# Two state-space layers and an expert layer in one kernel: expert blocks straight behind the scans, gates carried in the rows, first tile's chain ahead of tile 1 and the expert weights

## The chip, the cores and the metric

The kernel runs on one core of one Trainium2 chip. A core has TensorE (PE in the profile: matmuls, with the loading of their weights shown as PEld), VectorE (DVE), ScalarE (ACT), GpSimd (POOL) and SyncE (SP, which here only issues transfers). The metric is the device time of one execution in microseconds (us). Before the change it was 742.68 us, the median of 3 runs (739.88 to 743.37).

## The reference

Sixteen sequences of audio samples are cut into 249 overlapping patches of 64 samples each, so there are 3984 tokens, and each is embedded into 128 channels:

```python
h = tok(x, W, pos)                        # patches @ W.T + pos
h = h + attn(layernorm(h))                # 2 layers of a selective state-space scan
h = h + moe(layernorm(h))                 # top 2 of 8 experts
# attn, per layer:  dt = softplus(y @ Wdt + bdt); B = y @ WB + bB; C = y @ WC + bC
#   a = exp(dt * A);  b = dt * y * B;  state_t = a_t * state_(t-1) + b_t    (128 channels x 16 states)
#   y = relu(sum_n(state * C) + D * y) @ Wlin + blin ;   at the end y @ Wdec + bdec
# moe:  p = softmax(x @ Wr + br); the best two experts e get the gates p_e
#   out = sum over the two of  p_e * (relu(x @ W1_e + b1_e) @ W2_e + b2_e)
```

## The kernel before

**Scans.** The sequences go in 8 tiles of two (498 tokens). A tile and a layer make a *slot*, 16 in all, numbered 0 to 15. A slot has 16 groups (`i` in the code) of 128 rows (8 channels by 16 states). For a group, SP reads the step sizes from memory into `spreadt`, ACT makes `decay` (L673), PE spreads dt*y (L1339) into PSUM, DVE multiplies by B (L958, "drive") and runs the scan (L979). POOL multiplies two groups at once by C (L459, `hc_all`), and PE sums over the states (`sum_states`, L1238). There are four state buffers: scan `i` waits until POOL has done group `i - 4`.

The rest of a layer (projections, layer norm, the routing) is put between the groups of later slots. `place()` is the table that says behind which group each step stands, and the five engines read the same table. The last line of slots is written apart: slot 13 is layer 0 of tile 7, slot 14 is layer 1 of tile 6 and must also turn slot 13's result into the inputs of slot 15, which is layer 1 of tile 7.

**Start.** Tile 0 is loaded first, then on SP the constants, all expert weights (`w_up` 2.1 MB, `w_down` 2.6 MB), ten parameters and the filling of spare rows. The other 14 sequences (`rows`, "tiles 1 to 7" below) are loaded from POOL's queue. PE works on tile 0 up to the dt projection, then waits for those rows and embeds tile 1, and goes on with tile 0's B and C.

**Routing.** For each tile DVE picks two experts per token by some 20 small operations (`route_op`, numbers 0 to 21) and gives every token a seat in its expert's queue. POOL scatters the rows into `queue` in device memory (L438): 8 indirect transfers a tile, 4 for each of the two choices. A row is 128 channels and one number, the place of its result.

**Blocks.** The queues are cut into 70 *blocks* of 128 rows. A table made on DVE (`table_op`, `set_table`) tells where each block starts and which expert it has; the first 36 blocks (`EARLY`) hold rows of tiles 0 to 5 alone, so they need neither of the last two tiles. For a block SP loads the rows (`xg`, 4 buffers); PE transposes them (L1403), ACT copies the transpose (L741) and the expert's weights (L756), PE does `up` (4 matmuls, L1409), ACT and DVE do the relu (L746, L1084), PE does `down` (4 matmuls, L1419), DVE adds the bias (`finish`, L1093) into `ysb`, of which there are 2 buffers. POOL copies the block's offsets (L481, `goes_now`) and scatters the results into device memory (L486); in the loop there is one more tiny operation (L485, `held`). Behind the scans, and before the first block, stand the rest of tile 6's routing, the table, and the end of tile 7 up to its layer norm; tile 7's routing stands beside blocks 0 to 8, its scatters on POOL beside blocks 10 to 25.

**End.** When all results are stored, both choices of each tile are read back (`yb`), multiplied by their gates and added to the residual: six tiles on DVE (8 operations of 128 x 128 each, L1159), two on POOL (L508 to L512). ACT issues the 8 output transfers.

## Time and profile before

| | |
|---|---|
| median of 3 runs | 742.68 us |
| the profiled execution: its time, its span | 742.0 us, 740.2 us |
| PE, DVE, POOL, ACT busy | 73%, 78%, 67%, 55% |
| first scan starts, last scan ends | 40.65 us, 529.50 us |
| last store of results has landed | 713.49 us |

The span is the time from the first to the last instruction; the kernel's own time is 1.8 us above it. The stages follow one another: a start of 41 us, scans to 529.5, a gap without blocks to about 553, blocks to 713.5, and the end. A row of the timeline has the start, the duration (from the first to the last of a merged group), the engine, the line, the operation, output<-input and the count; in brackets stands how long the engine was idle before it, and what ended that.

### The profile page before, as it was taken

The numbers are of one execution on the slowest core, as the hardware profiler recorded it, in microseconds if no ns is written. First come the engines' busy times: TensorE is split into PE (matmuls) and PEld (weight loads), VectorE is DVE, ScalarE is ACT, GpSimd is POOL, SyncE is SP. The second block draws the span as 40 slices with busy tenths as digits, with TensorE's granted clock in tenths as the row PEclk, the third lists the DMA queues.
The fourth block names the chain that finished last, engine by engine and source line by source line (L and its number), as shares of the span: only waits on it lengthen the run. The fifth ranks groups of instructions, "written<-read, shape, count | busy, mean of one in ns | idle before, by whom it ended". The sixth has DMA issues, their size and how long they took to land. (4 is left out here: it accounts for less than half of the span.)

```text
span 740.2 us, 12608 instructions
## 1 busy us (share of the span) xinstructions
PE 536.9 (73%) x2610; PEld 287.6 (39%) x2611; DVE 577.4 (78%) x1148; ACT 404.0 (55%) x816; POOL 493.7 (67%) x424
## 2 busy tenths in 40 slices
PE   5466854987888678687687777658569977999920
PEld 3121221323233223223222322212249966999910
DVE  3188999899999999999999999598835433444438
ACT  3163754766566666576476554545346644666600
POOL 0037667566598789879869958586855566667653
PEclk8575986898877898797799767868779999999975
DMA  8876674865866748568486485448022222222245
GB/s 235 212 192 147 166 180 113 233 155 125 205 148 180 182 119 234 130 169 207 110 218 170 134 213 153 110 109 207 19 47 60 68 70 70 67 63 58 63 147 198
DMA packets 70608, 105.25 MB, mean 142 GB/s; under 512 B 13865, under 2 KB 64910, under 8 KB 70320
## 3 DMA queue, kind: packets, MB, share of 16 engines
q1 hardware_dynamic: 60368, 91.15, 49.1%
q0 software_dynamic: 7584, 9.18, 4.3%
q10 hardware_dynamic: 2624, 4.58, 1.8%
q8 instruction: 10, 0.16, 0.1%
q14 instruction: 22, 0.18, 0.1%
HBM read 81.15 MB, written 15.98 MB: 131 GB/s over the span
## 5 line engine op out<-in xcount | busy, mean ns | idle before, releaser
L459 POOL TENSOR_TENSOR hc_all<-state_all,C 128x996 f32<-128x996 f32 x128 | 272.1, 2127 | 147.1 <-DVE state_all L979 107.0
L979 DVE TENSOR_TENSOR_SCAN state_all<-decay,psum 128x498 f32<-128x498 f32 x256 | 300.6, 1177 | 2.3 <-ACT decay L673 1.9
L673 ACT ACTIVATE decay<-spreadt,acol 128x496 f32<-128x496 f32 x256 | 178.9, 705 | 126.5 <-DMA spreadt<-steps 81.2
L1339 PE MATMUL psum<-S_dx,spreadr 128*128 128x498 f32 x256 | 164.2, 656 | 94.1 <-DVE state_all L979 47.5
L958 DVE TENSOR_TENSOR psum<-psum,B 128x498 f32<-128x498 f32 x256 | 168.6, 663 | 23.9 <-PE psum L1339 23.1
L1339 PEld LDWEIGHTS psum<-S_dx,spreadr 128*128 128x128 f32 x256 | 56.3, 224 | 237.6 <-DVE state_all L979 138.9
L486 POOL DMA_INDIRECT results<-hT,goes_now x70 | 69.4, 992 | 47.1 <-issue 25.8
L1238 PE MATMUL psum<-hc_all,gath 128*32 128x498 f32 x512 | 89.3, 781 | 14.1 <-POOL hc_all L459 13.9
L438 POOL DMA_INDIRECT queue<-staged,seats x64 | 83.1, 1299 | 24.4 <-issue 12.8
L1419 PE MATMUL psum<-moe_all,hc_all 128*128 x560 | 77.9, 283 | 10.2 <-DVE hc_all L1084 9.9
L1093 DVE TENSOR_TENSOR hT<-psum,moe_all 128x128 f32<-128x128 f32 x70 | 20.4, 292 | 79.2 <-DMA results<-hT,goes_now 74.5
L1409 PE MATMUL psum<-hT,hc_all 128*128 128x128 f32 x560 | 76.3, 280 | 0.7 <-ACT hT L741 0.7
L1419 PEld LDWEIGHTS psum<-moe_all,hc_all 128*128 128x128 f32 x560 | 68.8, 194 | 15.4 <-issue 14.5
L1409 PEld LDWEIGHTS psum<-hT,hc_all 128*128 128x128 f32 x560 | 70.1, 196 | 2.0 <-issue 1.0
L756 ACT COPY hc_all<-moe_all 128x516 f32 x70 | 43.5, 622 | 49.3 <-DVE hc_all L1084 46.2
L1084 DVE TENSOR_SCALAR hc_all<-psum,hc_all 128x128 f32<-128x128 f32 x140 | 42.3, 343 | 6.5 <-PE psum L1409 3.6
L746 ACT ACTIVATE hc_all<-psum,hc_all 128x128 f32<-128x128 f32 x140 | 44.1, 370 | 0.9 <-PE psum L1409 0.9
L1197 PE MATMUL psum<-Y,wdt 128*128 128x498 f32 x32 | 28.4, 986 | 7.5 <-DVE Y L839 6.4
L1238 PEld LDWEIGHTS psum<-hc_all,gath 128*32 128x32 f32 x512 | 11.6, 124 | 51.6 <-POOL hc_all L459 31.5
L1255 PE MATMUL psum<-wr,xn 128*128 128x8 f32 x64 | 16.0, 378 | 12.6 <-DVE xn L870 12.6
L741 ACT COPY hT<-psum 128x128 f32<-128x128 f32 x70 | 18.3, 262 | 10.1 <-PE psum L1403 9.5
L1229 PE MATMUL psum<-Y,dskip 128*32 128x498 f32 x128 | 22.9, 797 | 0.4 <-ACT act_y L584 0.4
(177 smaller groups left out, 615.7 us busy)
## 6 DMA issues: line engine op xcount, KB each, us to landing
spreadt<-steps SPq DMA_DIRECT2D x256, 249.0 KB, 5.3
xg<-queue SPq DMA_DIRECT2D x70, 64.5 KB, 1.9
steps<-dt SPq DMA_DIRECT2D x16, 249.0 KB, 2.6
S_dx<-dx_lo SPq DMA_DIRECT2D x32, 124.5 KB, 2.3
S_dx<-dx_hi SPq DMA_DIRECT2D x30, 124.5 KB, 2.3
moe_all<-w_down SPq DMA_DIRECT2D x1, 2560.0 KB, 22.2
moe_all<-w_up SPq DMA_DIRECT2D x1, 2064.0 KB, 12.5
moe_all<-results SPq DMA_DIRECT2D x8, 256.0 KB, 6.5
```

What stands on the lines that cost most here:

```text
L438: nc.gpsimd.indirect_dma_start(out=queue, out_offset=bass.IndirectOffsetOnAxis(ap=seats[0:n, j, k:k + 1], axis=0), in_=staged[0:n, j, k, : ...
L459: nc.gpsimd.tensor_tensor(hc_all[:, (i % 8) * TOK:(i % 8 + 2) * TOK].rearrange("p (g n) -> p g n", g=2), state_all[:, i % 4:i % 4 + 2, :], ...
L486: nc.gpsimd.indirect_dma_start(out=results, out_offset=bass.IndirectOffsetOnAxis(ap=goes_now[b][:], axis=0), in_=ysb[b][:], in_offset=None ...
L673: nc.scalar.activation(decay[i % 4][:, :, 1:LENGTH], spreadt[i % AHEAD][:, :, 1:LENGTH], ACT.Exp, scale=acol[:, layer, group(i):group(i) + ...
L746: ins = nc.scalar.activation(hid[b][:, f, :], up_out(b, f), ACT.Relu, bias=up_w[b][:, HIDDEN + f:HIDDEN + f + 1])
L756: nc.scalar.copy(up_w[b][:], up_all[:, bass.ds(e, 1), :].rearrange("p e n -> p (e n)")).then_inc(up_copied, 1)
L958: nc.vector.tensor_tensor(bank(DX + i % 4), bank(DX + i % 4), B[par][:], ALU.mult).then_inc(b_done, 1)
L979: nc.vector.tensor_tensor_scan(state[i % 4], decay[i % 4][:].rearrange("p b t -> p (b t)"), bank(DX + i % 4), 0.0, ALU.mult, ALU.add).then ...
L1238: ins = nc.tensor.matmul(psum[32 * quad:32 * quad + 32, NSUM * BANK:NSUM * BANK + TOK], gath[:, group(i) % 4, :], hc[i % 8][:], start=Fals ...
L1339: nc.tensor.matmul(bank(DX + i % 4), spreadr[:, g % 8, :], S_dx[par][:, g // 8, :], start=True, stop=True).then_inc(rep_dx, 1)
L1409: ins = nc.tensor.matmul(up_out(b, f), up_w[b][:, 128 * f:128 * (f + 1)], xT[b][:], start=True, stop=True)
L1419: ins = nc.tensor.matmul(bank(4 + b, 128), hid[b][:, f, :], down_all[:, bass.ds(e, 1), 128 * f:128 * (f + 1)].rearrange("p e n -> p (e n)" ...
```

## The change

It touches five places.

1. Start: on PE, B and C of tile 0 come ahead of tile 1. On SP `w_up` waits until the rows of tiles 1 to 7 have landed, `w_down` goes in 8 pieces between the step-size loads of slots 0 and 1, and the spare rows are filled in slot 2.
2. Slots 13 to 15: the table of places is written anew for slots 14 and 15. In slot 14 the two products for the next slot (`dx`, `dx_lo`) go from POOL to DVE, and tile 5's seats are made there. In slot 15 the block table is made, the weights of the first two blocks are copied, and POOL does all 8 scatters of tile 5.
3. Blocks start behind the last scan. All that is left of tiles 6 and 7 stands beside blocks 0 to 29 (`beside`); tile 6 is scattered beside blocks 6 to 13, tile 7 beside blocks 22 to 29. `xT`, `ysb`, the weights' copies and the hidden layer now all lie in `hT`.
4. A row has 130 numbers: the gate is the last. `finish` gets a second operation that multiplies by it. There are 4 `ysb` buffers and 4 `stored` semaphores; the wait for a free buffer stands on DVE. For blocks 0 to 35 POOL uses `goes` directly, without the copy.
5. End: the gates are already in, so each tile takes two additions of 128 x 512, all on DVE.

The start on PE, before and after (mean_w are filler matmuls; Y,wb and Y,wc are B and C of tile 0; rows,wtok is the embedding of tile 1):

```order
L1197 MATMUL psum<-Y,wdt 128x498 [waits y0_done,consts,project_in]
L1167 MATMUL psum<-rows,wtok 128x498 [waits rest_in]
L1201 MATMUL psum<-Y,wb 128x498 [waits z_done]
L1180 MATMUL psum<-hT,cen_w 128x498 [waits h_done]
L1206 MATMUL psum<-Y,wc 128x498 [waits b_ready]
```

```order
L1221 MATMUL psum<-Y,wdt 128x498 [waits y0_done,consts,project_in]
L1326 MATMUL psum<-mean_w 128x128
L1225 MATMUL psum<-Y,wb 128x498 [waits z_done]
L1191 MATMUL psum<-rows,wtok 128x498 [waits rest_in]
L1230 MATMUL psum<-Y,wc 128x498 [waits b_ready]
L1204 MATMUL psum<-hT,cen_w 128x498 [waits h_done]
```

The wait for the other tiles' rows (rest_in) stood ahead of B and now stands behind it.

POOL from its last product of the scans into the blocks, before and after (queue is a scatter of rows, results a store of a block):

```order
L459 TENSOR_TENSOR hc_all<-state_all,C 128x996 [waits nsum_done,scan_done] x2
L438 DMA queue<-staged,seats 34688x129 x4
L438 DMA queue<-staged,seats 34688x129 [waits r_places,r_staged,r_seats]
L438 DMA queue<-staged,seats 34688x129 x7
L481 COPY goes_now<-goes 128x1 [waits goes_ready]
L486 DMA results<-hT,goes_now 8192x128 [waits y_ready,goes_set]
```

```order
L448 DMA queue<-staged,seats 34688x130 x2
L469 TENSOR_TENSOR hc_all<-state_all,C 128x996 [waits nsum_done,scan_done]
L482 DMA results<-hT,goes 8192x128 [waits y_ready,goes_ready] x7
L448 DMA queue<-staged,seats 34688x130 [waits r_places,r_staged,r_seats]
L482 DMA results<-hT,goes 8192x128 [waits y_ready,goes_ready]
L448 DMA queue<-staged,seats 34688x130
```

The 12 scatters between the scans and the first store are gone: 4 of them stand in slot 15, 8 between stores.

DVE at the end, one tile of six before, one of eight after:

```order
L1159 SCALAR_TENSOR_TENSOR moe_all<-moe_all,gates,htok 128x128 [waits yb_in5]
L1159 SCALAR_TENSOR_TENSOR moe_all<-moe_all,gates,htok 128x128 x3
L1159 SCALAR_TENSOR_TENSOR moe_all<-moe_all,gates 128x128 [waits half_sum]
L1159 SCALAR_TENSOR_TENSOR moe_all<-moe_all,gates 128x128 x3
```

```order
L1131 TENSOR_TENSOR hT<-hT,goes 128x128 [waits y_biased]
L1184 TENSOR_TENSOR moe_all<-moe_all 128x512 [waits yb_in0]
L1186 TENSOR_TENSOR moe_all<-moe_all,htok 128x512 [waits half_sum]
L1184 TENSOR_TENSOR moe_all<-moe_all 128x512 [waits yb_in1]
```

Eight small operations a tile became two long ones, and the gate's product (hT<-hT,goes) stands once in every block.

The diff, cut to its core (ACT's `beside` goes like PE's):

```diff
-ROW = CHANNELS + 1
+ROW = CHANNELS + 2
...
-        goes = sb("goes", [128, BLOCKS], i32)
+        goes = sb("goes", [128, BLOCKS, 2], i32)
...
-        goes_now = [sb(f"goes_now{b}", [128, 1], i32) for b in range(2)]
+        goes_now = [sb(f"goes_now{b}", [128, 1], i32) for b in range(4)]
...
-        ysb = lay(hT, 256, CHANNELS)
-        up_w = lay(hc_all, 0, UP)
-        hid = [v.rearrange("p (f m) -> p f m", f=FCH) for v in lay(hc_all, 2 * UP, FCH * 128)]
+        ysb = [hT[:, 256 + b * CHANNELS:256 + (b + 1) * CHANNELS] for b in range(4)]
+        up_w = lay(hT, 768, UP)
+        hid = [v.rearrange("p (f m) -> p f m", f=FCH) for v in lay(hT, 768 + 2 * UP, FCH * 128)]
...
-                 route=(None, TILES - 3, TILES - 4, None))
+                 route=(None, TILES - 3, TILES - 4, TILES - 3))
...
+            if h == SLOTS - 3:
+                at.update(scatters=(5, 7, 9, 11))
             if before_last:
...
+                at.update(scatters=(2, 4, 6, 8), dve_dx=True, sum2=1, sum3=3, relu=4, diag=5, lin=6, lin_b=7, wdt=8, z=8, abs=9, wb=9,
+                          exp=10, b=10, ln=11, wc=11, c=12, dt=8, dx=9, dx_hi=12, dx_lo=11, r_xn=2, r_logit=8, r_pexp=11,
+                          r_prefix=15, r_seat_chain={n: 14 + (n - 19) / 2 for n in range(19, 22)}, r_seats=None)
+                at["r_chain"] = {**{n: 6.5 + n / 2 for n in range(3)}, **{n: 9 + (n - 3) // 2 / 2 for n in range(3, 19)}}
...
             if last:
-                at.update(sum3=2, relu=3, diag=5, lin=6, lin_b=7, dec=8, resid=9, r_cenm=10, r_cen=10, r_sq=11, r_var=12, r_ln=13,
-                          r_rstd=14, r_xn=14, r_trh=11, r_htok=12, r_logit=None, r_pexp=None, r_trx=None, r_staged=None,
-                          r_chain={}, scatters=(5, 7, 9, 11))
+                at.update(sum3=3, relu=4, diag=6, lin=6, lin_b=7, dec=8, resid=10, r_cenm=10, r_cen=11, r_sq=12, r_var=13, r_ln=14,
+                          r_rstd=14, r_xn=13, r_trh=12, r_htok=13, r_prefix=-1, r_seat_chain={}, r_seats=1, r_logit=None, r_pexp=None, r_trx=None, r_staged=None,
+                          r_chain={}, scatters=(1, 3, 5, 7, 9, 11, 13, 13))
...
-            sp.dma_start(up_all[:], w_up).then_inc(moe_in, 16)
-            sp.dma_start(down_all[:], w_down).then_inc(moe_in, 16)
...
-            sp.wait_ge(pad_set, 3)
...
+            sp.wait_ge(rest_in, 32)
+            sp.dma_start(up_all[:], w_up).then_inc(moe_in, 16)
...
+                    if early(h, 2) and i % 4 == 2:
+                        e = 4 * h + i // 4
+                        sp.dma_start(down_all[:, e, :], w_down[:, e, :]).then_inc(moe_in, 16)
+                    if early(h, 3) and h == 2 and i < BLOCKS - FEWEST + 1:
+                        if i == 0:
+                            sp.wait_ge(pad_set, 3)
+                        spare_rows(i)
...
-            with sp.Fori(1, 4) as j:
+            with sp.Fori(1, 7) as j:
...
-            with sp.Fori(4, 4 + EXPERTS // 2) as j:
+            with sp.Fori(7, 7 + EXPERTS // 4) as j:
                 quad(j)
...
-                    if project and at["dx"] in (i, i + 1):
+                    if project and not at["dve_dx"] and at["dx"] in (i, i + 1):
                         step_times_y(project[0], project[1])
...
-                    for n in (i, i + 1):
-                        if route[2] is not None and n in at["scatters"]:
-                            scatter(route[2], scatter_half(h, layer), at["scatters"].index(n))
+                    for q, where in enumerate(at["scatters"]):
+                        if route[2] is not None and where in (i, i + 1):
+                            scatter(route[2], scatter_half(h, layer) if len(at["scatters"]) == CHUNKS else q // CHUNKS, q % CHUNKS)
...
             run_slots(pool, slot)
-            for k in range(CHUNKS):
-                scatter(TILES - 3, 1, k)
-            for j in range(TOP):
-                for k in range(CHUNKS):
-                    scatter(TILES - 2, j, k)
...
-            def store_rows(b, m, n, before_):
-                if before_ is not None:
-                    pool.wait_ge(stored[b], before_)
...
+            for m in range(EARLY):
+                pool.wait_ge(goes_ready, m + 1)
+                pool.wait_ge(y_ready, m + 1)
+                store_rows(m % 4, goes[:, m, 0:1])
+                if 6 <= m < 6 + TOP * CHUNKS:
+                    scatter(TILES - 2, (m - 6) // CHUNKS, (m - 6) % CHUNKS)
+                if 22 <= m < 22 + TOP * CHUNKS:
+                    scatter(TILES - 1, (m - 22) // CHUNKS, (m - 22) % CHUNKS)
+
+            def store_later(m, b, n, nth, copies):
+                pool.wait_ge(stored[b], nth)
                 pool.wait_ge(goes_ready, n)
-                nc.gpsimd.tensor_copy(goes_now[b][:], goes[:, bass.ds(m, 1)]).then_inc(goes_set, 1)
-                pool.wait_ge(goes_set, n)
+                nc.gpsimd.tensor_copy(goes_now[b][:], goes[:, bass.ds(m, 1), 0:1].rearrange("p m c -> p (m c)")).then_inc(goes_set, 1)
...
-                store_rows(m % 2, m, m + 1, 16 * (m // 2) if m >= 2 else None)
-                if m >= 10 and m % 2 == 0:
-                    n = (m - 10) // 2
-                    scatter(TILES - 1, n // CHUNKS, n % CHUNKS)
...
-            for n, t in enumerate(POOL_TILES):
-                pool.wait_ge(yb_in[t], 32)
...
+                store_rows(b, goes_now[b][:])
...
+                nc.scalar.copy(staged[:, :, :, CHANNELS + 1:ROW],
+                               gates[:, bass.ds(t, 1), :, :].rearrange("p t j k -> p (t j) k").unsqueeze(3))
...
+            c_rows(0, 0, 0)
+            centred(1, POST)
...
+                    if at["table"] and i == 12:
+                        act.wait_ge(moe_in, 16 * (1 + EXPERTS))
+                        act.wait_ge(t_ready, 1)
+                        copy_up(0, 0)
+                    if at["table"] and i == 15:
+                        copy_up(1, 1)
...
-            lin_bias(SLOTS - 1, 1, k=0)
-            route_staged(TILES - 2)
...
+            def beside(m):
+                if m == 1:
+                    relu(SLOTS - 1)
+                    act.wait_ge(r_trx, TILES - 1)
+                    act.wait_ge(scattered, 128 * (TILES - 2))
+                    staged_rows(TILES - 2, 0)
+                elif m == 2:
+                    staged_rows(TILES - 2, 1)
+                    staged_places(TILES - 2)
+                elif m == 3:
+                    lin_bias(SLOTS - 1, 1, k=PRE)
+                elif m == 4:
+                    residual(TILES - 1, k=PRE)
+                elif m == 6:
+                    route_seats(TILES - 2)
+                    route_centred(TILES - 1, k=PRE)
+                elif m == 7:
...
+                elif m == 17:
...
+            for b in range(4):
+                act.wait_ge(stored[b], 16 * ((BLOCKS - b + 3) // 4))
...
-            nc.vector.memset(ones, 1.0).then_inc(t_step, 1)
-            steps[0] += 1
-            for n in range(TABLE_OPS):
-                table_op(0, n)
...
-            set_table(0)
...
+                        if at["dve_dx"] and i == at["dx"]:
+                            step_times_y(x, l)
+                        if at["dve_dx"] and i == at["dx_lo"]:
+                            low_dx(x)
...
+                    if at["table"]:
+                        for n in range(4 * i, 4 * i + 4):
+                            if n < TABLE_OPS + 3:
+                                first_table(n)
+                        if i == 8:
+                            set_table(0)
...
+            def finish(q, n, uses):
+                e = expert_of(n - 1)
+                dve.wait_ge(down_done, n)
+                if not early(uses, 1):
+                    dve.wait_ge(stored[q], 16 * uses)
+                nc.vector.tensor_tensor(ysb[q][:], bank(4 + q % 2, 128),
+                                        down_all[:, bass.ds(e, 1), HIDDEN:DOWN].rearrange("p e n -> p (e n)"),
+                                        ALU.add).then_inc(y_biased, 1)
+                dve.wait_ge(y_biased, n)
+                gate = goes[:, n - 1, 1:2] if isinstance(n, int) else goes[:, bass.ds(n - 1, 1), 1:2].rearrange("p m c -> p (m c)")
+                nc.vector.tensor_tensor(ysb[q][:], ysb[q][:], gate.bitcast(f32).to_broadcast([128, CHANNELS]),
+                                        ALU.mult).then_inc(y_ready, 1)
...
+            def beside(m):
+                if m < 4:
+                    for n in range(3 + 4 * m, 7 + 4 * m):
+                        route_op(TILES - 2, n)
+                elif m == 5:
+                    for n in range(19, OPS):
+                        route_op(TILES - 2, n, counts_in=PRE)
...
-            def quad(j):
+            for m in range(32):
+                turn(m, m % 4, m // 4)
+                beside(m)
...
+            for t in range(TILES):
...
-                    for k in range(CHUNKS):
...
+                first, second = (yb[:, t, j, :, :].rearrange("p k d -> p (k d)") for j in range(TOP))
+                nc.vector.tensor_tensor(second, second, first, ALU.add).then_inc(half_sum, 1)
+                dve.wait_ge(half_sum, t + 1)
+                nc.vector.tensor_tensor(first, second, htok[:, t, :], ALU.add).then_inc(summed, 1)
...
             project_dt(0, 0, 1)
+            keep_busy(1)
+            project_b(0, 0)
             pe.wait_ge(rest_in, 32)
             first_tokens(1, POST)
-            project_b(0, 0)
+            project_c(0, 0)
             centre(1, POST)
-            project_c(0, 0)
-            keep_busy(1)
+            keep_busy(2)
...
+                    if at["table"] and i == 10:
+                        pe.wait_ge(r_staged, 2 * (TILES - 2))
+                        turn_table(0, PRE)
...
-            sum_states(SLOTS - 1, 3)
-            linear(SLOTS - 1, 1, k=0)
-            route_prefix(TILES - 2)
-            decode(SLOTS - 1, TILES - 1, k=1)
-            turn_table(0, NSUM)
...
+                    pe.wait_ge(resid_done, TILES)
+                    route_prefix(TILES - 2, k=PRE)
+                elif m == 6:
+                    pe.wait_ge(r_filled, TILES - 1)
+                    route_centre(TILES - 1, k=PRE)
+                elif m == 8:
+                    pe.wait_ge(r_cen, TILES)
+                    route_variance(TILES - 1, k=PRE)
+                elif m == 11:
+                    route_logits(TILES - 1, k=PRE)
+                elif m == 12:
...
-            with pe.Fori(2, 5) as j:
+            pe.wait_ge(r_htok, TILES - 1)
+            route_logits(TILES - 2, k=PRE)
+            sum_states(SLOTS - 1, 3)
```

## Rows read from the trace of the kernel before

**Rows 1.** Windows: us, then busy us (x count) per engine, PEclk, DMA share, GB/s.
```profile
530.00:554.00 24.00, 16.71 (x76) 9.64 (x76) 10.27 (x54) 8.35 (x21) 14.26 (x11) 0.71 0.17 39
...
620.00:700.00 80.00, 76.51 (x657) 73.64 (x656) 36.00 (x157) 52.01 (x156) 55.20 (x118) 1.00 0.24 64
```

**Rows 2.** Timeline of the start: PE, ACT, DVE and SP.
```profile
12.15 2.00 PE L1197 MATMUL psum<-Y,wdt 128*128 128x498 f32 x2 [1.76 <-DVE Y L839]
...
16.19 0.71 ACT L537 ACTIVATE zexp<-zexp,vec 128x498 f32<-128x498 f32 x1
...
26.74 0.50 PEld L1167 LDWEIGHTS psum<-rows,wtok 64*128 64x128 f32 x2 [14.13 <-DMA rows<-x_rows]
...
29.40 0.67 DVE L846 SCALAR_TENSOR_TENSOR dt<-zpre,zexp 128x498 f32<-128x498 f32 x1
...
30.10 0.68 DVE L851 TENSOR_TENSOR dx<-dt,Y 128x498 f32<-128x498 f32 x1
...
40.65 1.18 DVE L979 TENSOR_TENSOR_SCAN state_all<-decay,psum 128x498 f32<-128x498 f32 x1
```

**Rows 3.** DMA issues from 0 to 60 us: KB each, median us to landing.
```profile
moe_all<-w_down SPq DMA_DIRECT2D x1, 2560.0 KB, 22.2
moe_all<-w_up SPq DMA_DIRECT2D x1, 2064.0 KB, 12.5
```

**Rows 4.** Timeline of DVE and POOL where slot 14 starts.
```profile
466.15 4.20 POOL L459 TENSOR_TENSOR hc_all<-state_all,C 128x996 f32<-128x996 f32 x2
...
470.96 0.69 DVE L958 TENSOR_TENSOR psum<-psum,B 128x498 f32<-128x498 f32 x1 [6.27 <-PE psum L1339]
```

**Rows 5.** The line of dt on DVE: duration ns min/median/max.
```profile
L846 DVE SCALAR_TENSOR_TENSOR dt<-zpre,zexp x16: 650/1024/1229, 29.4 to 482.3; 128x498 f32<-128x498 f32 x16
```

**Rows 6.** Timeline (the DMA row: chain of waits) from the last scan to the blocks.
```profile
528.32 1.18 DVE L979 TENSOR_TENSOR_SCAN state_all<-decay,psum 128x498 f32<-128x498 f32 x1
...
535.11 0.17 DVE L1011 TENSOR_TENSOR tab<-fill,sml 128x8 f32<-128x8 f32 x1
...
536.62 3.85 DMA queue<-staged,seats
...
539.02 0.17 DVE L1068 SCALAR_TENSOR_TENSOR tab<-tab 128x8 f32<-128x8 f32 x1
...
553.54 1.92 PE L1409 MATMUL psum<-hT,hc_all 128*128 128x128 f32 x8
```

**Rows 7.** Timeline in the loop of blocks: PE, POOL, DVE.
```profile
657.87 0.99 POOL L486 DMA_INDIRECT results<-hT,goes_now  x1 [0.52 <-issue]
...
659.71 0.27 PE L1403 MATMUL psum<-ident,xg 128*128 128x128 f32 x1
...
659.85 0.99 POOL L486 DMA_INDIRECT results<-hT,goes_now  x1 [0.52 <-issue]
...
660.16 0.29 DVE L1093 TENSOR_TENSOR hT<-psum,moe_all 128x128 f32<-128x128 f32 x1 [0.88 <-DMA results<-hT,goes_now]
...
660.42 0.60 DVE L1084 TENSOR_SCALAR hc_all<-psum,hc_all 128x128 f32<-128x128 f32 x2
...
661.60 0.27 PE L1403 MATMUL psum<-ident,xg 128*128 128x128 f32 x1
```

**Rows 8.** Timeline of POOL beside blocks with a scatter.
```profile
582.11 1.22 POOL L438 DMA_INDIRECT queue<-staged,seats  x1 [0.30 <-issue]
...
587.56 1.21 POOL L438 DMA_INDIRECT queue<-staged,seats  x1 [0.30 <-issue]
```

**Rows 9.** Timeline of the end, and DMA issues from 705 us on.
```profile
716.89 1.14 DVE L1159 SCALAR_TENSOR_TENSOR moe_all<-moe_all,gates,htok 128x128 f32<-128x128 f32 x4 [6.92 <-DMA moe_all<-results]
718.06 3.84 DVE L1159 SCALAR_TENSOR_TENSOR moe_all<-moe_all,gates 128x128 f32<-128x128 f32 x4
...
736.56 1.14 DVE L1159 SCALAR_TENSOR_TENSOR moe_all<-moe_all,gates 128x128 f32<-128x128 f32 x4
...
moe_all<-results ACTq DMA_DIRECT2D x8, 256.0 KB, 7.0
```

440 lines of the change are left out of this document (211 added, 229 removed).

## The prediction

> **What bounds the kernel now.** I read the page's forty slices first: DVE is at 9 or more through the scans, PE at 9 in the blocks, and there are three weak stretches: the start, the place between scans and blocks, and the end. Then the chain of waits, which ran in the blocks through "results<-hT,goes_now", a store, more than through anything else. Then the timeline of each weak stretch.
>
> The start: tile 0's dt projection is on PE at 12.15 and its last activation ends at 16.90 on ACT, but dt itself is made on DVE only at 29.40, because DVE and PE both stand behind tile 1, whose rows came 14.13 us late [rows 2]. They shared the DMA engines with the expert weights, the larger part of which landed 22.2 us after its issue at 5.40, so at 27.6 [rows 3]. From the end of dt (30.07) to the first scan (40.65) it is 10.6 us [rows 2].
>
> The scans: DVE bounds them. The one long hole is 6.27 us at the third group of slot 14: PE, in order, stood at slot 13's sum, which waits for POOL's product that ended 468.25 [rows 4].
>
> Between the last scan (ends 529.50) and the second `up` (553.54) nothing of the blocks moves but block 0's `up` [rows 6]; PE's granted clock there is 0.71 [rows 1].
>
> The blocks: PE needs 1.89 us a block (from transpose 659.71 to 661.60), POOL 1.98 (from store to store, 657.87 to 659.85, nothing but its own work between), and DVE's bias waits for a store to land, 0.88 us [rows 7]. So POOL is the bound by 0.09 us, with two result buffers right behind it. Where a scatter stands between stores, two blocks take 5.45 us [rows 8].
>
> The end: 713.49 to 740.2, 26.7 us. DVE's own four operations took 3.84 us when POOL multiplied too, and 1.14 at the end when it did not [rows 9].
>
> **The change part by part** (against the profiled span of 740.2; the time is 1.8 above it, the median 0.7 above that).
>
> *Start.* The last activation ends at 16.90, dt takes 0.67, so 17.6 instead of 30.07. With 10.6 us behind it the first scan would be at 28.2. What is late next is the DMA queue of SP: the remaining rows, with some 1.4 MB in front instead of 6, should land near 15, and then `w_up` goes, ahead of dt's store in the same queue. From w_up landing at 17.4 to w_down at 27.6 some 2.6 MB of weights and 1.3 MB of the rest moved, so 2.1 MB alone takes 6 to 8 us, to about 22; dt's store and then the first step sizes come some 3 us later than free. First scan 31.5: 9 us gained. Ends: 12.5 (nothing in the way) and 5 (w_up wholly in front, and `w_down`'s pieces between the first eight step-size loads). The pieces are 0.33 MB each; in slots 0 and 1 they stand beside loads that ACT takes one in 2 us, so I count nothing more.
> The Trainium skill (DMA: Bandwidth & Descriptors, Queues, rings and completion order) says that each DMA engine consumes the descriptors of one ring in order. By that dt's store waits for all of w_up, and the gain would be near 8.
>
> *Slots 13 to 15.* In slot 14 PE comes to the sum at group 3 instead of 2 and to the projection at 8 instead of 4, and POOL has two products less, so most of the hole of 6.27 goes; the scan of group 2 needs POOL's same product, so not all. I take 6 (with small waits behind it). Added to DVE: two products of 128 x 498. One costs 0.68 from SBUF alone [rows 2], and the like operation dt, beside POOL's products, 1.02 in the median and 1.23 at most [rows 5]: 2.0. The block table in slot 15 took 4.1 us behind the scans, 535.0 to 539.2 with each step waiting for the last [rows 6]; in the slot it holds DVE as long, minus a little overlap: 3.8. Some 1 us of small waits of slot 15 goes under it. Sum: 6 - 2 - 3.8 + 1 = 1 gained. Ends: 4 gained (table steps hidden), 4 lost (the hole stays, by POOL). POOL's 8 scatters in slot 15, 8 x 1.5 = 12 beside 8 x 2.1 = 17, make 29, under DVE's 31.
>
> *From the last scan to the last landed store*, 184.0 us before (529.50 to 713.49).
> First, to the end of block 0's `down`: before 27 us. After: both last scatters stand ahead of POOL's last product, which then ends 3.9 behind the last scan; the last scatter lands 3.85 after its issue at 0.5 [rows 6], the rows' load takes 1.9 (the page), so the transpose is at 6.4 and `up` at 7. Two `up` and a `down` at the lower clock, at most 1.92 each [rows 6], a little less with their overlap: 13.
> Blocks 1 to 21: PE 21 x 1.89 = 39.7, and beside them the rest of tiles 6 and 7: five matmuls of 498 columns at half of 2.00 [rows 2] and five groups of four small ones of about 0.9, together some 9; 3 more for waits on ACT, which has 10 us of such work too: 52.
> Blocks 22 to 69 by POOL: a store without the copy is 0.99 + 0.30 = 1.29 [rows 7, 8]; a scatter is 5.45 - 2 x 1.97 = 1.51. Eight blocks with a scatter 22.4, six without 7.7, and 34 in the loop, whose sequence is unchanged, 67.3: together 97.5. Block 36 waits for the last scatter to land: 3 more, 100.5.
> Sum 13 + 52 + 100.5 = 165.5, so 18.5 gained. The four buffers take the wait for a store away, but what is late next is POOL itself, at 1.98, so the loop gains nothing from them. The gate's product on DVE is hidden: 0.60 + 0.29 + 0.29 + a copy [rows 7] is 1.4 of 1.98. Ends: PE alone, 13 + 69 x 1.89 + 9 + 5 = 157 (27 gained), and 174 (10 gained) if waits of the chain around tile 7 add 0.4 us to each of 21 blocks. Uncovered, the gate's product is the second rival.
>
> *End.* DVE starts 3.4 us after the last store landed as before [rows 9]; 16 additions of 512 columns at 0.70 (by 0.68 for 498) are 11.2, the last output 2.5 as before: 17.1. The reads land over about 11 us and the eight outputs now come beside them: 0.6 more. 17.7 instead of 26.7: 9 gained. Ends: 9.6 and 6.
>
> Sum: 9 + 1 + 18.5 + 9 = 37.5. Span 702.7, time 704.5.
>
> **The rivals.**
> *All terms at their good end*: 12.5 + 4 + 27 + 9.6 = 53, time 689. For it: none of the ends needs another. Against: POOL's 1.98 has to fall, and its sequence is the same in the loop. 0.12.
> *DVE becomes the bound of the blocks.* The gate's product has both inputs in SBUF. If it waited out POOL's indirect transfer, 0.99 each time, DVE's block would be 0.60 + 0.29 + 0.29 + 0.15 + 0.99 + waits of 0.15 = 2.47, and 69 blocks 170 instead of 152.5: 17.5 more, 722. For it: L1159 took 3.84 instead of 1.14 beside POOL [rows 9]. Against: that was arithmetic of POOL; a DVE operation on two SBUF tiles took 0.17 at 535.11, beside a scatter [rows 6]. 0.12.
> The Trainium skill (GPSIMD Engine Reference, Key points) says that GpSimd shares its SBUF interfaces with VectorE and contends with DVE instructions that have two SBUF inputs. By that this rival would be the case, if making descriptors takes the interface as arithmetic does; the row at 535.11 says it does not.
> *The start gives nothing*, because w_up, w_down and the step sizes get into each other's way up to slot 1: 704.5 + 9 = 713.5. 0.08.
> *Slower than before: PE stays at the lower clock in the blocks.* Its granted clock is 1.00 in the blocks, 0.71 between scans and blocks [rows 1]; at the lower level one `up` takes 1.92 [rows 6], so a block, which is an `up` and a `down`, 3.8 instead of 1.98 to 2.5. The level rose after PE had worked without a pause from 553.5 to about 557. If the work beside the blocks leaves holes that keep the lower level, every such block costs 1.5: the gain is gone at 25 blocks, and with 35 the time is 757. Against: PE has 90% of its time filled there by my count. 0.04.
>
> **How the numbers follow.** The forecast, 704.5, has 0.64 and a range of its own from 697 to 712. What a measurement can tell from no change is 0.5%, 3.7 us. Range for 8 in 10: 690 to 720. Low holds most of the first rival, high the third and a part of the second. Faster by over 0.5% in all cases but the last and a tail of unknown waits: 0.95; within 0.5% 0.02; slower 0.03.
>
> **What will show it.** The first scan between 28 and 35; no hole over 3 us at slot 14; block 0's `up` about 7 us behind the last scan; stores 1.98 apart in the loop and DVE no longer waiting for a store; POOL's stores beside scatters 2.8 apart; the end 17 to 18 us. The prediction is wrong if DVE's gate product lasts over 0.6 us, if stores in the loop are more than 2.1 or less than 1.92 apart, if the first scan is behind 36, or if PE's clock in the blocks is under 0.95.

## The result, and the profile after

The changed kernel took 724.9 us (median of 4 runs, 723.8 to 726.2) against 742.9 us for the kernel before: ratio 0.977, 95% interval 0.975 to 0.980. It is faster, by 18 us; 37.5 was forecast, and 724.9 is outside the range of 690 to 720. The span of the profiled execution is 722.0 us. The forecast failed in the stretch from the last scan to the last landed store, which was to give 18.5 us and gave 3.7, and in the scans, where slots 13 to 15 were to give 1 us and cost 5.7 (the other slots gave 0.4 back).

| step | forecast | measured |
|---|---|---|
| first scan | at 31.5, 9 gained | at 28.37, 12.3 gained |
| first scan to the end of the last | 1 gained | 488.85 before, 494.2 after: 5.4 lost |
| last scan to the end of block 0's `down` | 13 | 14.5 |
| blocks 1 to 21 | 52 | 56.3 |
| blocks 22 to 69, to the last landed store | 100.5 | 109.5 |
| the end | 17.7, 9 gained | 19.1, 7.6 gained |

The gains and losses are 12.3 - 5.4 + 3.7 + 7.6 = 18.2, and the two spans differ by 18.2. The block stages are read from the first and the last instruction of each (block 21's `down` at 593.4, 1.3 us ahead of its store; the last store lands at 702.9).

The start, from the timeline of SP and DVE after the change (columns as in the rows of the kernel before):

```profile
14.46 0.33 SPq L319 DMA_DIRECT2D moe_all<-w_up  x1
...
18.20 0.68 DVE L868 SCALAR_TENSOR_TENSOR dt<-zpre,zexp 128x498 f32<-128x498 f32 x1 [4.93 <-ACT zexp L535]
...
18.90 0.33 SPq L335 DMA_DIRECT2D steps<-dt  x1
...
22.97 1.23 SPq L343 DMA_DIRECT2D spreadt<-steps  x2
...
28.37 1.18 DVE L1076 TENSOR_TENSOR_SCAN state_all<-decay,psum 128x498 f32<-128x498 f32 x1
```

dt stands at 18.20 instead of 29.40, and the first scan comes 10.2 us behind it, 11.3 before [rows 2]. `w_up` goes ahead of dt's store in SP's queue, as the prediction had it, and the first step sizes are asked for 4.1 us behind that store.

The blocks in stretches, from the windows view (busy time of each engine with its instructions, the granted clock, the DMA engines' busy share, GB/s):

```profile
core 0: us, PE busy (x) PEld busy (x) DVE busy (x) ACT busy (x) POOL busy (x), PEclk, DMA share, GB/s
522.00:537.00 15.00, 8.62 (x43) 6.17 (x44) 3.29 (x14) 2.55 (x10) 5.05 (x4) 0.55 0.16 36
537.00:576.00 39.00, 36.94 (x293) 33.19 (x292) 23.01 (x105) 25.20 (x74) 21.91 (x21) 1.00 0.21 58
576.00:588.00 12.00, 10.13 (x81) 9.39 (x80) 6.85 (x31) 6.71 (x20) 6.17 (x7) 0.86 0.23 62
...
606.00:632.00 26.00, 18.26 (x132) 17.18 (x131) 9.18 (x37) 11.03 (x31) 15.55 (x15) 0.87 0.29 79
632.00:701.00 69.00, 64.88 (x563) 62.88 (x561) 42.38 (x168) 45.23 (x129) 46.66 (x101) 0.99 0.20 55
```

PE is full at full clock except in three places: up to 537, at 576 to 588, and at 606 to 632. The chain of waits names what made the last two and the end (start, length, then what it was):

```profile
577.17 3.99 DMA queue<-staged,seats
...
618.04 3.82 DMA queue<-staged,seats
623.00 1.87 DMA xg<-queue
625.90 2.07 PE psum L1442 x8
...
700.81 2.13 DMA results<-hT,goes_now
703.88 6.02 DMA moe_all<-results
```

Twice the chain is a scatter's landing. The first is the last scatter of tile 6: ACT's staged copy of the last tile waits for it at block 17, and PE behind ACT. The second is the last scatter of tile 7, ahead of block 36's load. Behind each, three groups of eight matmuls (one and a half blocks) take 1.3 to 2.07 us instead of 1.06; the granted clock has a mean of 0.86 and 0.87 in these stretches, and 1.00 in the one before the first of them.

### The profile page after: what moved, and what is told of

Read it like the earlier page. It is cut to its first block and busy times, and to the rows that moved or that the text cites. A ratio compares the mean times of both kernels' runs of the same rounds, so it can differ in the third digit from the quotient of the medians.

```text
span 722.0 us, 12448 instructions
## 1 busy us (share of the span) xinstructions
PE 537.7 (74%) x2614; PEld 289.4 (40%) x2615; DVE 596.3 (83%) x1188; ACT 406.2 (56%) x824; POOL 473.6 (66%) x366
## 5 line engine op out<-in xcount | busy, mean ns | idle before, releaser
L1442 PE MATMUL psum<-moe_all,hT 128*128 x560 | 78.1, 284 | 2.2 <-issue 1.4
L1432 PE MATMUL psum<-hT 128*128 128x128 f32 x560 | 77.7, 284 | 2.4 <-ACT hT L673 2.0
L1442 PEld LDWEIGHTS psum<-moe_all,hT 128*128 128x128 f32 x560 | 70.5, 198 | 7.0 <-issue 6.9
L1432 PEld LDWEIGHTS psum<-hT 128*128 128x128 f32 x560 | 71.4, 200 | 3.3 <-ACT hT L673 2.6
L482 POOL DMA_INDIRECT results<-hT,goes x36 | 35.8, 994 | 45.6 <-DVE goes L1108 41.1
L688 ACT COPY hT<-moe_all 128x516 f32 x70 | 43.6, 624 | 14.6 <-DVE hT L1113 6.6
L1113 DVE TENSOR_SCALAR hT<-psum,hT 128x128 f32<-128x128 f32 x140 | 42.4, 345 | 9.2 <-PE psum L1432 7.6
L482 POOL DMA_INDIRECT results<-hT,goes_now x34 | 34.0, 999 | 18.0 <-issue 16.5
L678 ACT ACTIVATE hT<-psum,hT 128x128 f32<-128x128 f32 x140 | 44.1, 371 | 1.0 <-PE psum L1432 1.0
L1262 PEld LDWEIGHTS psum<-hc_all,gath 128*32 128x32 f32 x512 | 11.3, 122 | 57.2 <-POOL hc_all L469 39.0
L1131 DVE TENSOR_TENSOR hT<-hT,goes 128x128 f32<-128x128 f32 x70 | 20.6, 295 | 6.8 <-DVE hT L1126 3.0
```

Of the source, the lines that this page charges most:

```text
L482: nc.gpsimd.indirect_dma_start(out=results, out_offset=bass.IndirectOffsetOnAxis(ap=offsets, axis=0), in_=ysb[b][:], in_offset=None, bound ...
L678: ins = nc.scalar.activation(hid[b][:, f, :], up_out(b, f), ACT.Relu, bias=up_w[b][:, HIDDEN + f:HIDDEN + f + 1])
L688: nc.scalar.copy(up_w[b][:], up_all[:, bass.ds(e, 1), :].rearrange("p e n -> p (e n)")).then_inc(up_copied, 1)
L1262: ins = nc.tensor.matmul(psum[32 * quad:32 * quad + 32, NSUM * BANK:NSUM * BANK + TOK], gath[:, group(i) % 4, :], hc[i % 8][:], start=Fals ...
L1432: ins = nc.tensor.matmul(up_out(b, f), up_w[b][:, 128 * f:128 * (f + 1)], xT[b][:], start=True, stop=True)
L1442: ins = nc.tensor.matmul(bank(4 + b, 128), hid[b][:, f, :], down_all[:, bass.ds(e, 1), 128 * f:128 * (f + 1)].rearrange("p e n -> p (e n)" ...
```

## The experiments

Every run changes the changed kernel, and each ratio is to the kernel before, from runs on the same chip. The runs stand on several chips, where the kernel before had medians of 740.3 to 743.3 us, so differences of medians between runs are rough. Stretches that no edit touched came out differently too: slots 0 to 12 together took 391.0 to 393.8 us (391.5 in the changed kernel), and the first scan came at 26.7 to 29.0 us with the same start. So gains under 3 us are read from the stretch of the trace that the edit touches and not from totals.

**1. The table's steps ahead of the odd scans.**

```diff
+                    if at["table"] and i % 2:
+                        for n in range(3 * (i - 1), 3 * (i - 1) + 6):
+                            if n < TABLE_OPS + 3:
+                                first_table(n)
                     dve.wait_ge(exp_done, 16 * h + i + 1)
...
                     if at["table"]:
-                        for n in range(4 * i, 4 * i + 4):
-                            if n < TABLE_OPS + 3:
-                                first_table(n)
```

> The changed kernel with one edit: the steps of the first block table, which stood behind the scans of groups 0 to 5 of the last slot, stand ahead of the scans of its odd groups, six at a time. There POOL's product of the pair before is over; behind an odd scan it has just begun. Theory A (a small DVE operation with two SBUF inputs waits out POOL's product of 2.1 us; three of the table's steps took 2.07 to 2.12 instead of 0.17): no table step is over 0.3 us, the last slot shrinks from 36.2 us to 30.5, the time falls by 5 to 6 us, ratio to the kernel before about 0.970 (0.9771 unedited). Rival B (the last slot is long because POOL issues eight scatters in it, and DVE waits for POOL's products): the waits only move to other instructions, the slot stays at 35 or more and the ratio within 0.001 of 0.977.

Measured: 719.7 us, ratio 0.968 (0.965 to 0.971). Theory A, 5.2 us. Slot 15, from DVE's and POOL's timelines of the changed kernel:

```profile
491.32 2.12 POOL L469 TENSOR_TENSOR hc_all<-state_all,C 128x996 f32<-128x996 f32 x1 [2.54 <-DVE state_all L1076]
...
491.39 2.07 DVE L989 TENSOR_TENSOR tab<-tab 128x8 f32<-128x8 f32 x1
...
503.69 2.12 DVE L1037 SCALAR_TENSOR_TENSOR tab<-tab 128x8 f32<-128x8 f32 x1
```

and the first of these steps in the experiment, same source line:

```profile
494.58 0.17 DVE L989 TENSOR_TENSOR tab<-tab 128x8 f32<-128x8 f32 x1
```

An operation on 8 columns lasts as long as POOL's product of 996 columns beside it, from 491.32 to 493.44. Three steps of the table did so; none is over 0.24 in the experiment. The products with B, which read PSUM and one SBUF tile, kept their 0.65 to 0.69 beside POOL throughout. Slot 15, from its first scan to the end of its last, is 35.0 us in the changed kernel, 29.8 with the steps moved, 28.3 before without any.

The Trainium skill (GPSIMD Engine Reference, Key points) says that GpSimd shares its SBUF interfaces with VectorE, with contention for DVE instructions with two SBUF inputs. The trace agrees where POOL computes, 2.07 for 0.17; where POOL only issues transfers, as beside the gate's product in the blocks (0.29 us, mean of 70), it shows none.

**2. All stores written out, no loop on POOL.**

```diff
-            for m in range(EARLY):
+            for m in range(BLOCKS):
                 pool.wait_ge(goes_ready, m + 1)
...
-            with pool.Fori(EARLY // 4, BLOCKS // 4) as j:
```

> The changed kernel with all 70 stores written out: no loop on POOL, so no copy of the rows' numbers to goes_now and no held product in blocks 36 to 69. Theory A (POOL's 1.98 us a store is the only bound of the loop, and the PE runs ahead of it over four buffers): stores come 1.3 us or PE's 1.9 apart, the last store lands about 3 us behind the last down instead of 14, so 9 to 11 us earlier, ratio about 0.963. Rival B (PE, DVE or ACT need 1.98 a block as well, and what POOL saves is waiting): the stores stay at 1.95 to 1.98 and only the lag goes partly, at most 4 us, ratio 0.972 or more.

Measured: 722.2 us, ratio 0.971 (0.968 to 0.974), 2.7 us by the medians where 9 to 11 were expected. Theory A fell on its premise; the time is nearer to rival B, which had the stores at 1.95 or more. POOL in the loop of the changed kernel, then PE and POOL in the experiment:

```profile
659.04 1.01 POOL L482 DMA_INDIRECT results<-hT,goes_now  x1 [0.51 <-issue]
...
660.05 0.19 POOL L498 COPY goes_now<-goes 128x1 int32 x1
...
661.03 0.99 POOL L482 DMA_INDIRECT results<-hT,goes_now  x1 [0.52 <-issue]
```

```profile
659.73 0.27 PE L1408 MATMUL psum<-ident,xg 128*128 128x128 f32 x1
...
660.87 0.98 POOL L482 DMA_INDIRECT results<-hT,goes  x1 [1.33 <-DVE goes L1090]
...
663.52 0.27 PE L1408 MATMUL psum<-ident,xg 128*128 128x128 f32 x1
```

POOL is the bound at 1.98 to 1.99 a block. When it is taken away, POOL waits 0.9 to 1.3 us a store and PE is the bound at 1.89 to 1.90, transposes from 659.73 to 663.52 for two blocks. The expectation had PE ending 11 us ahead of POOL; in the trace the last `down` of the changed kernel ends 3.6 us ahead of the issue of the last store. From store 36 to store 69 it is 63.4 us instead of 65.6, so the loop is worth 2.2 us.

**3. Own staging buffers for the last tile.**

```diff
+        staged_of = lambda t: staged2 if isinstance(t, int) and t == TILES - 1 else staged[:]
...
                     act.wait_ge(r_trx, TILES)
-                    act.wait_ge(scattered, 128 * (TILES - 1))
```

> The changed kernel with buffers of their own for the staged rows and the seats of the last tile, so that ACT at block 17 doesn't wait for the last scatter of the tile before to land. Theory A (that wait makes the hole at 581 and the lower clock behind it): PE waits under 0.5 us at block 17, and blocks 17 to 21 come 4 to 6 us sooner; of this at most 4 stay at block 36, ratio 0.972 to 0.975. Rival B (block 36 waits for the last scatter, and POOL sets when that comes): the gain at block 17 is given back before block 36, the time within 1 us of the unedited kernel, ratio 0.976 to 0.978.

Measured: 720.3 us, ratio 0.969 (0.966 to 0.973). At block 17, PE of the changed kernel and PE of the experiment:

```profile
582.79 1.67 PE L1432 MATMUL psum<-hT 128*128 128x128 f32 x8 [1.67 <-ACT hT L673]
...
584.46 1.91 PE L1442 MATMUL psum<-moe_all,hT 128*128 x8
```

```profile
582.14 1.16 PE L1435 MATMUL psum<-hT 128*128 128x128 f32 x8 [0.33 <-ACT hT L677]
...
583.70 1.15 PE L1445 MATMUL psum<-moe_all,hT 128*128 x8
```

The wait of 1.67 us and the lower clock are gone. From store 0 to store 21 it is 52.9 us instead of 55.9; from the last scan to the issue of the last store 175.0 instead of 178.2. So some 3 us at the place, and they are kept to the end, which rules out rival B; theory A had 4 to 6. The median says 4.6, of which the rest is within what untouched stretches vary. At block 36 PE still waits 5.37 us.

**4. Padding, one transfer behind each load.**

```diff
-                quad(j)
+                free = [sp.snap(4 * j - 3 + b) for b in range(4)]
                 for e in range(4):
+                    load(4 * j + e, e, free[e])
```

> The changed kernel with the eight padding transfers of the blocks 28 to 35 put one behind each load instead of four behind four loads. Theory A (they hold SP for 3.9 to 4.3 us in front of a load, and PE waits for the rows): no load of those blocks is late, but load 36 still waits for the last scatter, so only 0 to 1.5 us are gained, ratio 0.975 to 0.977. Rival B (the hole of 5.5 us ahead of block 36 is the padding's, not the scatter's): 3 us or more, ratio 0.973 or less.

Measured: 724.0 us, ratio 0.975 (0.971 to 0.978). PE's wait of 1.19 us for a load at 610 us is gone, the one ahead of block 36 stays at 5.05 us: theory A, the scatter makes that hole.

**5. The last tile's later steps two or three blocks earlier (with 3).**

```diff
-                elif m == 17:
+                elif m == 15:
                     act.wait_ge(r_trx, TILES)
...
-                elif m == 20:
+                elif m == 18:
                     pe.wait_ge(r_staged, 2 * TILES)
...
-                if 22 <= m < 22 + TOP * CHUNKS:
+                if 19 <= m < 19 + TOP * CHUNKS:
```

> The kernel with own staging buffers for the last tile, and that tile's later steps two or three blocks earlier: staged rows at blocks 15 and 16 instead of 17 and 18, its count at block 18 instead of 20, its seats at 19 instead of 21, its scatters at POOL's blocks 19 to 26 instead of 22 to 29. Theory A (ahead of block 36 everything waits for the last scatter to land, 5.4 us of PE, and behind it PE has the lower clock for some blocks; POOL has 5 us of idle time before the first of these scatters): block 36's rows come 4 to 6 us sooner, PE's wait there is under 1 us and its clock stays up, time 5 to 8 us under that with the staging buffers alone (720.3), ratio 0.959 to 0.963. Rival B (POOL is full from the first scatter on, so stores are late instead, and what is saved at block 36 was waiting of POOL anyway): 0 to 2 us, ratio 0.966 to 0.969.

Measured: 716.1 us, ratio 0.966 (0.963 to 0.968). That is 4.2 us under run 3 by the medians, under theory A (5 to 8) and over B (0 to 2); the ratio is at B's lower end. PE around block 36 of the changed kernel, and its longest waits there in the experiment:

```profile
624.91 0.48 PE L1426 MATMUL psum<-ident,xg 128*128 128x128 f32 x1 [5.50 <-DMA xg<-queue]
625.90 2.07 PE L1442 MATMUL psum<-moe_all,hT 128*128 x8 [0.51 <-issue]
```

```profile
609.29 0.33 PE L1429 MATMUL psum<-ident,xg 128*128 128x128 f32 x1 [1.65 <-DMA xg<-queue]
610.39 1.15 PE L1445 MATMUL psum<-moe_all,hT 128*128 x8 [0.78 <-issue]
...
618.62 1.15 PE L1445 MATMUL psum<-moe_all,hT 128*128 x8 [1.81 <-DVE hT L1116]
```

Here 5.50 became 1.65 us and no group of eight matmuls is over 1.15: the clock holds. From the last scan to the issue of the last store it is 171.2 us, 3.8 under run 3 and 7.0 under the changed kernel. So the two edits together give back 7.0 of the 14.8 us by which this stretch missed the forecast.

**6. Slot 13's scatters where they were.**

```diff
-            if h == SLOTS - 3:
-                at.update(scatters=(5, 7, 9, 11))
```

> The changed kernel with the four scatters of slot 13 where they were before: ahead of POOL's products of groups 8, 10, 12, 14 and not one pair earlier. Theory A (slot 13 lasts 32.4 us instead of 29.1 because the second scatter now stands ahead of POOL's dx_lo, 1.5 us; SP holds the next slot's step sizes behind dx_lo, so ACT's decay and DVE's scan are late): slot 13 is 29 to 30 us, dx_lo 1.5 us earlier in the slot; of the 3 us at most 1 comes back as a wait in slot 14: time 2 to 3 us less, ratio 0.973 to 0.974. Rival B (slot 13 is longer because slot 14's work differs, PE's order of sums and projections there): slot 13 stays at 32, ratio 0.977.

Measured: 726.4 us, ratio 0.980 (0.977 to 0.983): not faster, both theories missed. Slot by slot, from its first scan to that of the next (slot 15 to the end of its last), in us:

| kernel | slot 13 | slot 14 | slot 15 |
|---|---|---|---|
| before | 29.1 | 39.5 | 28.3 |
| changed | 32.4 | 35.3 | 35.0 |
| 6: slot 13's scatters back | 28.9 | 40.7 | 35.0 |
| 12: last two scatters together | 36.2 | 35.3 | 29.8 |
| 14: fourth scatter in slot 14 | 28.9 | 38.1 | 29.8 |

Slot 13 is back to 29 as A said, but slot 14 takes 5.4 more. So slot 13's 3.2 us in the changed kernel were the price of slot 14's gain, which the prediction had booked without it. Runs 12 and 14 have the table's steps moved as in run 1, so their slot 15 is compared with 29.8.

**7. `w_up` in slot 3 instead of the start.**

```diff
-            sp.wait_ge(rest_in, 32)
-            sp.dma_start(up_all[:], w_up).then_inc(moe_in, 16)
...
+                    if early(h, 4) and h == 3 and i == 2:
+                        sp.dma_start(up_all[:], w_up).then_inc(moe_in, 16)
```

> The changed kernel with the load of w_up taken out of the start and put into slot 3. Theory A (w_up, 2.1 MB on the queue that brings dt's store and the first step sizes, cost nothing: in the changed kernel the first scan came 10.2 us behind dt, and in the kernel before 11.3): the first scan stays at 27 to 28.4 us, ratio 0.976 to 0.978. Rival B (w_up holds the first step sizes back by 3 us, as the prediction had it): first scan at 25 to 25.5, ratio 0.973.

Measured: 728.6 us, ratio 0.983 (0.980 to 0.986): slower than the changed kernel. The first scan came at 28.88, no sooner, theory A. dt's store was answered 3.1 us after its issue instead of 4.1, and from dt to the first scan it was 9.8 us instead of 10.2. Kernels with the unedited start have 9.5 to 11.2 there, so all that can be said is that `w_up` held back the first scan by about 1 us at most, not 3. In slot 3 it costs 4.7 us (33.75 instead of 29.05); ACT and DVE there:

```profile
130.14 0.71 ACT L697 ACTIVATE decay<-spreadt,acol 128x496 f32<-128x496 f32 x1 [5.70 <-DMA spreadt<-steps]
...
130.88 1.19 DVE L1076 TENSOR_TENSOR_SCAN state_all<-decay,psum 128x498 f32<-128x498 f32 x1 [4.04 <-ACT decay L697]
```

The Trainium skill (DMA: Bandwidth & Descriptors, Queues, rings and completion order) says that on each DMA engine descriptors are consumed in ring order. The trace agrees in slot 3, where ACT waits 5.70 us for step sizes queued behind 2.1 MB; at the start the order is the same and only the size of the wait was misjudged.

**8 and 9. All edits together, with and without the edit of run 6.**

> All edits together on the changed kernel: table steps ahead of odd scans, slot 13's scatters as before, all stores written out, own staging buffers and the earlier chain of the last tile, padding one transfer behind each load. If the single gains add (5.2 for the table's steps, 2.5 for slot 13, 2.7 for the written-out stores, 4.6 for the staging, 6 for the chain, 0.9 for the padding): 22 us, 703, ratio 0.946. If the gains before block 36 overlap (POOL is the bound up to there and sets the time whichever wait goes): 708 to 712, ratio 0.953 to 0.958.

> All edits together as in the combined kernel, but slot 13's scatters left where the change put them. Theory A (moving them back gave 3.4 us in slot 13 and took 5.3 in slot 14, because the last scatter then stands ahead of the POOL product that slot 14's third scan waits for): slots 13 and 14 together 67.7 us instead of 69.9, time 2 us under the combined kernel: 707.4, ratio 0.956. Rival B (the two slots come out the same beside the other edits): 709.4, ratio 0.9587.

Measured: with it 709.4 us, ratio 0.959 (0.955 to 0.962); without it 708.7, ratio 0.955 (0.952 to 0.957). Single gains do not add, 15 to 16 us of 22. Slots 13 and 14 are 69.9 and 67.6 us, as A said; the intervals of the two totals overlap, so only the trace shows it.

**10. Idle matmuls in PE's last hole (on 9).**

```diff
             route_logits(TILES - 2, k=PRE)
+            keep_busy(18, ROUTE)
             sum_states(SLOTS - 1, 3)
```

> The same as the kernel beside it, with 18 idle matmuls of 128 columns on PE in the hole behind the last logits, where PE waits 5.4 us for POOL's last product. Theory A (the lower clock of the blocks' start is what the hole leaves behind: eight matmuls of up took 2.05 and 2.08 us instead of 1.05): up takes 1.1 in both first blocks, the first down comes 2.5 to 4 us sooner, time 2.5 to 4 us less, ratio lower by 0.004. Rival B (the start of the blocks is bound by ACT, DVE and the loads, and the clock is hidden): up is shorter but the first down comes within 1 us of where it was, ratio the same within 0.001.

Measured: 704.3 us, ratio 0.949 (0.946 to 0.952): theory A. PE of run 9, then of run 10:

```profile
524.12 1.89 PE L1249 MATMUL psum<-hc_all,gath 128*32 128x498 f32 x8 [5.04 <-POOL hc_all L474]
526.52 0.47 PE L1413 MATMUL psum<-ident,xg 128*128 128x128 f32 x1 [0.52 <-DMA xg<-queue]
527.40 2.04 PE L1419 MATMUL psum<-hT 128*128 128x128 f32 x8 [0.40 <-issue]
```

```profile
519.46 7.17 PE L1313 MATMUL psum<-mean_w 128*128 128x128 f32 x36
526.55 1.04 PE L1249 MATMUL psum<-hc_all,gath 128*32 128x498 f32 x8
...
528.26 1.13 PE L1419 MATMUL psum<-hT 128*128 128x128 f32 x8 [0.40 <-issue]
```

The sum and `up` take half as long, and the first `down` starts 11.8 instead of 13.9 us behind the last scan, though the idle work ends behind POOL's product. To the issue of the last store it is 164.2 instead of 167.7 us, 3.5 of the 4.4 by which the medians differ: 2.5 of it at the first store, and 1.0 between stores 36 and 69 (62.5 instead of 63.5), for which no run shows a cause.

**11. Two result buffers instead of four.**

```diff
-        ysb = [hT[:, 256 + b * CHANNELS:256 + (b + 1) * CHANNELS] for b in range(4)]
+        ysb = [hT[:, 256 + b % 2 * CHANNELS:256 + (b % 2 + 1) * CHANNELS] for b in range(4)]
```

> The changed kernel with two result buffers instead of four (the kernel before had two); all else as changed. Theory A (POOL at 1.98 us a store bounds the loop, two buffers are just enough there, but where scatters stand between stores, stores come in pairs and DVE then waits for a store to land, and PE for DVE): the loop is unchanged, blocks 6 to 13 and 22 to 29 lose 0 to 0.4 us each, together 0 to 4 us: ratio 0.977 to 0.982. Rival B (the four buffers are what lets POOL run at 1.98 without a wait): the loop is over 2.05 a store, 3 us or more on top, ratio over 0.983.

Measured: 727.7 us, ratio 0.982 (0.978 to 0.985), so 2.8 us slower by the medians; the intervals touch, and the trace decides. From the last scan to the issue of the last store it is 183.0 instead of 178.2. Between stores 36 and 69 it is 68.9 instead of 65.6 us, 2.09 a store. So the size is within theory A's, but 3.4 of the 4.8 us stand in the loop, where rival B put them and A had nothing.

**12. Slot 13's last two scatters together, 13 idle matmuls (on 10).**

```diff
-                at.update(scatters=(5, 7, 9, 11))
+                at.update(scatters=(7, 9, 11, 11))
```

> The kernel with the idle matmuls (704.3), with 13 of them instead of 18, and the scatters of slot 13 ahead of POOL's products of groups 8, 10 and, the last two together, 12. Theory A (two things are bound to POOL's order in slot 13: dx_lo must have no more than one scatter in front of it, and the last scatter must be out before the products that slot 14's third scan waits for): slot 13 is 29 us as in the run with the scatters as before, slot 14 is 35.5 us as in the changed kernel, 3 us less than both, and the 18 matmuls, which ended 2 us behind POOL's product, cost 1.5 to 2 us less: time 699 to 701, ratio 0.943 to 0.946. Rival B (the two slots trade the same time whatever the order, since POOL has the same work in both): slots 13 and 14 together stay at 67.7 to 68.2, time 702.5 to 703, ratio 0.947 to 0.948.

Measured: 707.9 us, ratio 0.955 (0.950 to 0.959): the wrong way, and outside both theories. POOL and DVE:

```profile
445.58 1.33 POOL L453 DMA_INDIRECT queue<-staged,seats  x1 [0.20 <-issue]
452.91 1.32 POOL L453 DMA_INDIRECT queue<-staged,seats  x1 [6.00 <-issue]
```

```profile
456.51 1.19 DVE L1066 TENSOR_TENSOR_SCAN state_all<-decay,psum 128x498 f32<-128x498 f32 x1 [7.57 <-POOL hc_all L474]
```

POOL stood still 6.00 us ahead of a scatter that has no semaphore in front of it, and the first scan of slot 14 waited for the product behind it. The same scatter stalled 2.06 us in the changed kernel and 3.49 in the kernel before. In the 7 us ahead of it the DMA engines' share was 1.03.

**13 and 14. 13 idle matmuls alone; and slot 13's fourth scatter in slot 14.**

```diff
-                at.update(scatters=(5, 7, 9, 11))
+                at.update(scatters=(7, 9, 11, 99))
...
+                    if at["held_back"] in (i, i + 1):
+                        scatter(route[2], 1 - scatter_half(h, layer), CHUNKS - 1)
```

> The kernel with all edits and 13 idle matmuls instead of 18 (the scatters of slot 13 as the change has them). Theory A (the 18 ended 1.9 us behind POOL's last product, so five fewer give 1.5 to 2 us back): the first down 10.5 to 11 us behind the last scan instead of 11.8, time 702 to 703, ratio 0.947 to 0.948. Rival B (the rows' load, which waits for the last scatter to land, is the last to come there): the first down stays at 11.5 to 12.3 us behind the last scan and the time at 704, ratio 0.949 to 0.950.

> The same, with three of slot 13's scatters one pair later (as in the kernel before) and the fourth put into slot 14 behind POOL's product of groups 2 and 3; slot 14's own four scatters start at group 5 instead of 2. Theory A (the fourth scatter stalls POOL because the step sizes of the next slot fill the DMA engines when it is issued; in slot 14 they come only as fast as ACT takes them): no POOL stall over 1 us, slot 13 is 29 us, slot 14 is 35 to 36, together 3 us less than 67.7, time 3 us under the kernel beside it, ratio lower by 0.004. Rival B (the stall belongs to that scatter, by its number or its place in the program, wherever it stands): POOL stands still 2 to 6 us ahead of it in slot 14 too, slot 13 is 29 and slot 14 is 38 or more, no gain.

Measured: 703.3 us, ratio 0.949 (0.947 to 0.952), and 704.0, ratio 0.950 (0.948 to 0.953). Run 13 against run 10 stays open: the first `down` is 11.2 us behind the last scan, between the two expectations, and the time is the same. In run 14 the stall is gone (POOL, the fourth scatter), but not the time:

```profile
457.91 1.34 POOL L452 DMA_INDIRECT queue<-staged,seats  x1 [0.18 <-issue]
```

```profile
482.43 1.08 ACT L611 COPY staged<-psum 128x512 f32<-128x512 f32 x2 [9.41 <-DMA queue<-staged,seats]
```

```profile
484.57 1.19 DVE L1067 TENSOR_TENSOR_SCAN state_all<-decay,psum 128x498 f32<-128x498 f32 x1 [2.71 <-ACT decay L685]
```

So the stall belongs to the place and not to that scatter. But slot 14's own scatters now come three groups later, ACT's staged copy waits 9.41 us for them, and the last decay of slot 14 is late behind it. Slot 14 takes 38.1 us, as rival B had it, but for another reason. Slots 13 and 14 are 67.0 us together, 67.5 in run 13: the time was moved once more.

Runs 10, 13 and 14 can't be told apart and are the fastest kernels: 0.949 to 0.950 of the kernel before, and 0.971 to 0.973 of the changed one by the ratio of the ratios.

## Why the prediction was right or wrong

*Start: right in mechanism, the size off by 3.3 us.* The mis-sized term is what `w_up` holds back. It was put at some 3 us; run 7 shows 0.9 at dt's store and about 1 at most at the first scan. The bound "nothing in the way", 12.5, came out at 12.3, partly by luck: dt was ready at 18.9, not 17.6, and the stretch from there to the first scan was 9.5 us, not 10.6.

*Slots 13 to 15: wrong in sign, 6.7 us.* Two terms failed. The table's steps were to make slot 15 longer by 2.8 us, priced by rows where POOL made no product beside them [rows 6]; it came 6.7 longer, and 1.5 where run 1 took them out of POOL's way. And slot 13, where four scatters moved by one pair, was not priced at all: 3.2 us. The term for slot 14, 6 for the hole less 2 for two products, has the right number (4.2 gained) but not by itself: with slot 13's scatters where they were, the hole is back and slot 14 takes 40.7 us, more than the 39.5 before (run 6). Slots 13 and 14 together gained 0.9 us, not 4.

What made slot 13 longer is in the trace. The scatter that now stands ahead of POOL's product of groups 12 and 13 was issued after a pause of 2.06 us, and the first scan of slot 14 needs that product, because there are four state buffers. POOL's two rows, then DVE's (the second POOL row is two products, the first of them over at 452.1):

```profile
448.63 1.33 POOL L448 DMA_INDIRECT queue<-staged,seats  x1 [2.06 <-PE psum L1262]
449.99 4.21 POOL L469 TENSOR_TENSOR hc_all<-state_all,C 128x996 f32<-128x996 f32 x2
```

```profile
452.26 1.19 DVE L1076 TENSOR_TENSOR_SCAN state_all<-decay,psum 128x498 f32<-128x498 f32 x1 [2.13 <-ACT decay L697]
```

The view names ACT's decay for this wait, but the decay of that scan had been ready since 449.3 (another one ended at 452.2). In runs 6, 12 and 14 as well, the first scan of slot 14 starts 0.1 to 0.2 us behind the end of that product. The expectation of run 6 had another path: POOL's dx_lo stands 1.5 us later behind a second scatter, and the next slot's step sizes with it. That delay is in the trace, but it is not the last to end, and run 12, which takes the second scatter away from dx_lo, made slot 13 longer still, 36.2 us.

*From the last scan to the last landed store: the step that failed, 14.8 of the 19.3 us by which the span exceeds the forecast 702.7.* Block 0 took 14.5 instead of 13, and 1.4 of that stand ahead of `up`. The last scatter was to be issued 0.5 us behind the last scan (522.61); both last scatters stand behind the product before the last, and it came at 1.5:

```profile
522.48 1.33 POOL L448 DMA_INDIRECT queue<-staged,seats  x1 [0.20 <-issue]
524.12 1.32 POOL L448 DMA_INDIRECT queue<-staged,seats  x1 [0.31 <-issue]
```

The lower clock of this stretch had been counted. Blocks 1 to 21 took 4.3 more: the 3 us "for waits on ACT" did not hold the wait for tile 6's last scatter with the clock behind it. Run 3 takes that wait away and gives 3.0 of the 4.3 back; the rest stays open.

Blocks 22 to 69 took 9.0 more. Their sum was made of POOL's rates, and the rates were nearly right (1.99 a store in the loop, 2.8 to 2.9 beside a scatter). Two things were not. 3.4 us were put at nothing: 1.3 from the end of block 21's `down` to its store, and 2.1 for the last store to land. The other 5.6 lie between stores 21 and 69, which are 106.1 us apart and not 100.5. Most of it is that the 3 us for block 36's wait were mis-sized: PE, DVE and ACT stood 5.5 to 6.7 us, PE came back at the lower clock and took 5 us for what takes 3, and POOL stood 5.16 and 2.59 us ahead of stores 34 and 35. The first:

```profile
629.69 0.98 POOL L482 DMA_INDIRECT results<-hT,goes  x1 [5.16 <-DVE goes L1108]
```

The edits of runs 3 and 5 together give 7.0 of the 14.8 us back. What was argued in the last rival, that a hole leaves the lower clock behind it, is what happened, twice and for one and a half blocks each, not for 35.

*The four buffers.* "The loop gains nothing from them" is right against the kernel before (1.98 a store, now 1.99). But with two buffers the changed loop is at 2.09 (run 11), so the four keep off a cost that the prediction did not see. That this cost comes from the gate's product behind each landed store is likely, but no run isolates it.

*End: right in mechanism, 1.4 us off.* The additions are 16 of 0.69 as forecast. What is late next is the DMA engines (busy tenths from 700 to 741 us, about 1 us a digit; the outputs with count, size and median landing):

```profile
DMA  0001899999999999999920000000000000000000
...
out<-moe_all ACTq DMA_DIRECT2D x8, 256.0 KB, 5.9
```

They are full from 704 to 720 us, with 4.2 MB of reads and 2.1 of outputs; the outputs land after 5.9 us, after 2.0 before. The last output took 3.9 us from the last addition, 2.5 were counted.

*The rivals.* The gate's product lasts 0.29 us, so DVE did not become the bound. "The start gives nothing" was the opposite of what came. The contention that the second rival was made of did occur, in slot 15, where nothing had been priced for it.

*What would show it.* The first scan is inside 28 to 35, stores are 1.99 apart in the loop and DVE does not wait for a store there, stores beside scatters are 2.8 to 2.9 apart, and no hole of DVE in slot 14 is over 2.2 us; these held. Block 0's `up` came 8.4 us behind the last scan, not 7; the end was 19.1, not 17 to 18; and the clock in the blocks was 0.96 in the mean of 537 to 702 us, but fell under the 0.95 named in two stretches, to 0.86 and 0.87.

## What to carry to other kernels

Where a small operation on two SBUF tiles is put on DVE beside POOL's arithmetic, price it with POOL's operation, not with its own duration, and place it where POOL has nothing to compute. When a load waits for a scatter, price the hole with the lower clock that PE has behind it, and look whether the buffer that makes the wait can be doubled or the scatter issued a few blocks earlier; in the one hole where idle matmuls were tried, they gave more than they cost (3.5 us, run 10). An instruction moved one place up in an in-order queue has a price in the slot that it leaves as well as a gain in the slot that it serves: here four orders of the same scatters moved 3 to 7 us between two slots and none took them away.

## What the runs showed of the hardware that was not expected

- A DVE operation of 8 columns on two SBUF inputs took 2.07 to 2.12 us beside a POOL product that lasted 2.12, and 0.17 to 0.24 elsewhere; beside POOL's indirect transfers such operations kept their 0.17 and 0.29.
- A load of 2.1 MB cost about 1 us at most at the start and 4.7 us inside a slot.
- POOL stood still 2.06 us (changed kernel) to 6.00 us (run 12) ahead of one scatter while the next slot's step sizes filled the DMA engines. Full engines alone are not enough: at 384 to 390 us of the changed kernel their share was 1.00 and two scatters went out there without a stall; and in run 14 the same scatter, put into slot 14, went out without one. What else it takes stays open.
- Four orders of slot 13's scatters gave slots 13 and 14 together 67.0, 67.7, 69.6 and 71.5 us.
